# Table 7 picked beside table 6 in a recommendation tower, and the picks spread anew over the layers' items

## The chip, the cores and the metric

The kernel runs on one core of a Trainium2 chip. The metric is the device time of one execution in microseconds (us). Engines are named as in the profile: TensorE (PE, its weight loads PEld), VectorE (DVE), ScalarE (ACT), GpSimd (POOL) and SyncE (SP).

## What is computed

For each of 2048 samples, one row of 128 numbers is looked up in each of 26 tables. Together with the sample's dense features these are 27 vectors; the products of all pairs of them (351) go with the dense features into three layers.

```python
e = jnp.stack([tbl_0[ids[:, 0]], tbl_1[ids[:, 1]], ..., tbl_25[ids[:, 25]]], axis=1)
combined = jnp.concatenate([dense_features[:, None, :], e], axis=1)      # (2048, 27, 128)
interactions = jnp.einsum('bfd,bgd->bfg', combined, combined)            # all pairs, upper triangle kept
h = jnp.concatenate([dense_features, interactions_flat, dense_features], axis=1)
h = jnp.maximum(h @ W_top1 + b_top1, 0.0)                                # 607 -> 512
h = jnp.maximum(h @ W_top2 + b_top2, 0.0)                                # 512 -> 256
y = h @ W_top3                                                           # 256 -> 1
```

Tables 8, 9, 10, 13, 19 and 21 have 1000 rows, tables 0, 1, 6 and 7 (and seven others) 1250, the rest 12500 or 125000.

## The kernel before

The batch is cut into 16 tiles of 128 samples; two tiles are a chunk of 256. For every tile all 26 looked-up vectors and the dense ones must stand in `emb` with the 128 features on the partitions. There are two ways to get them there.

**Gathered** tables (17 of them) go through GpSimd: one indirect DMA for each table and tile (L436) brings 128 rows into a slot of `rows` (five slots, one "unit" of 4, 4, 3, 3 or 3 tables each, `UNIT_SIZES`). TensorE transposes a unit into the bank `unit_ps` (L449), and ScalarE copies it into `emb` (L586). GpSimd may be five units ahead.

**Picked** tables (nine, in five "turns", `TURNS`) are loaded whole into SBUF at the start, cut into 8 or 10 parts of 128 rows. ScalarE rounds each to float32r (L657), and VectorE subtracts to get the rest (L704), so that `halves` holds a high and a low half. A "pick" is one part of one turn for one chunk: VectorE compares the ids of 256 samples for each table of the turn with the part's row numbers (L695 in the first chunk, L698 later) into a slot of `one_hot` (ring of four), and TensorE multiplies high and low half by it (L483): four matmuls of 256 columns where the turn has two tables, two where it has one. Turn 4 has table 6 alone. ScalarE copies a finished turn into `emb` (L619). The ids come as broadcast DMAs on SyncE (L334) into six slots of `ids_sb`, one for each turn and chunk.

When a tile is complete, 64 small products of `emb` with itself (four batches "gram", L466) give the pair products; ScalarE copies them to `stage` (L604), SyncE writes them to a scratch in HBM and reads them back as `raw_pairs` (L293, L297, L306), VectorE splits these into two halves (L721, L723; the "pairs" events k = 0, 1, 2), and the layers (L536) run on them: 16 items of the first layer, 8 of the second, 2 of the third per chunk.

The order of TensorE's, ScalarE's and VectorE's work is one list, `schedule()` (L136). The picks of chunk 0 stand between its units. From tile 1 on, `filler(t)` (L114) gives a slot for each tile: the batches of tile t - 1, picks of the chunk to come, and the items of earlier chunks, and the units of tile t are dealt in between by column counts. In odd slots 22 of the 44 picks of a chunk (`ODD_PICKS`) are merged evenly with the 16 first-layer items, behind the three pairs events; in even slots 12 of the other 22 are merged with the 10 items of the second and third layer, and the rest stands behind them without items. The first three picks of each slot (two in the first) stand ahead of the batches. VectorE builds the one-hot of a pick when the event four picks earlier comes up in the list.

The raw tables share memory at the start: turns 0 and 1 lie in `stage`, turn 2 in the third slot of `emb` (`spare`), turns 3 and 4 in `stage` again, behind the splits of turns 0 and 1 (`STAGED_BEHIND`, waits on `low_split` at L387). SyncE issues in program order: table, ids, table of each turn, then the pair weights (`raw_wp`, into `hidden`), the ids of the next chunk and the other weights (L398 to L402).

Of the kernel before, what the change touches and what calls it, by code (L numbers as in the profile page):

```python
# [36 lines left out]

TURNS = [([8, 9], 8), ([10, 13], 8), ([0, 1], 10), ([19, 21], 8), ([6], 10)]
PICKED = [f for of_turn, _ in TURNS for f in of_turn]
# [7 lines left out]

STAGED = (0, 1)
STAGED_BEHIND = {3: 0, 4: 1}
PART_AT = {f: sum(PARTS_OF[g] for g in PICKED[:n]) for n, f in enumerate(PICKED)}  # L50
ALL_PARTS = sum(PARTS_OF[f] for f in PICKED)
RING = 4
ID_SLOTS = 6


UNIT_SIZES = [4, 4, 3, 3, 3]
NU = len(UNIT_SIZES)
# [20 lines left out]
SCRATCH_DMAS = 2 * MEMBERS  # L78
ODD_PICKS = 22
L1_ITEMS = [(acc, k) for acc, k in MLP_ITEMS if acc < H1_TILES]  # L80
# [33 lines left out]
def filler(t):  # L114

    gram = [("gram", t - 1, b) for b in range(GRAM_BATCHES)]

    if t % 2 == 0:
        picks = [("pick", t // 2, n) for n in range(ODD_PICKS, PICKS)]
        if t < 4:  # L120
            return picks[:3] + gram + picks[3:]
        _, two, three = layers((t - 4) // 2)
        return picks[:3] + gram + merge(picks[3:15], two + three) + picks[15:]
    c = (t + 1) // 2
    picks = [("pick", c, n) for n in range(ODD_PICKS)] if c < CHUNKS else []
    if t == 1:
        return picks[:2] + gram + picks[2:]
    q = (t - 3) // 2
    one, two, _ = layers(q)
    split = [("pairs", q, k) for k in range(PAIR_TILES)]  # L130
    if t == TILES - 1:
        return split + gram + one + two
    return picks[:3] + split + gram + merge(picks[3:], one)


def schedule():  # L136


    out = [("table", n) for n in turn_tables(0)]
    for u in range(NU):  # L140
        out.append(("unit", 0, u))
        if u < NT:
            picks = [("pick", 0, n) for n in range(PICK_END[u - 1] if u else 0, PICK_END[u])]
            tables = [("table", n) for n in turn_tables(u + 1)] if u + 1 < NT else []
            out += picks[:2] + tables + picks[2:]
    out.append(("weights",))
    for t in range(1, TILES):
        items = filler(t)
        total = sum(columns(x) for x in items)
        done, u = 0, 0  # L150
        for x in items:
            out.append(x)
            done += columns(x)
            while u < NU - 1 and done * UNIT_END[-1] >= total * UNIT_END[u]:
                out.append(("unit", t, u))
                u += 1
        out += [("unit", t, v) for v in range(u, NU)]

    out += [("gram", TILES - 1, b) for b in range(GRAM_BATCHES)] + [("write",)]
    one, two, three = layers(LAST_Q)  # L160
    out += layers(LAST_Q - 1)[2] + [("pairs", LAST_Q, k) for k in range(PAIR_TILES)] + one
    out += [("dense",)] + two

    for k in range(PAIR_TILES):
        out += [("pairs", LAST_Q + 1, k), ("sums", k)]
    return out + three + sum(layers(LAST_Q + 1)[1:], [])
# [10 lines left out]
def build(nc, gathered_ids, picked_ids, x_t, x_p, tables, w_pairs, w_dense_a, w_dense_b, b1, w2, b2, w3, eye, row_of, out):  # L177
# [7 lines left out]
    with ExitStack() as ctx:  # L185
        def sb(name, shape, dt=F32):
            return ctx.enter_context(nc.sbuf_tensor(name, shape, dt))
# [14 lines left out]
        one_hot = sb("one_hot", [P, RING, 2 * CHUNK], F32R)  # L202
        stage = sb("stage", [P, sum(PARTS_OF[f] for turn in STAGED for f in TURNS[turn][0]) * DIM])
        raw_pairs = sb("raw_pairs", [PAIR_ROWS, PAIR_TILES, CHUNK])
# [19 lines left out]

        spare = emb[:, EMB_SLOTS - 1].rearrange("d q f s -> d (q f s)")
        raw_tables = []
        for turn, (of_turn, parts) in enumerate(TURNS):
            before = STAGED_BEHIND.get(turn, turn)
            home, base = (stage, PART_AT[TURNS[before][0][0]]) if before in STAGED else (spare, 0)
            for n in range(len(of_turn)):  # L230
                at = (base + n * parts) * DIM
                raw_tables.append(home[:, at:at + parts * DIM])
        wxb_at = 2 * max(PART_KINDS) * DIM
# [92 lines left out]
        def _(sp):  # L326
# [11 lines left out]
            def load_table(n):  # L338
                f = PICKED[n]
                sp.dma_start(raw_tables[n], tables[f].rearrange("(p r) d -> p (r d)", r=PARTS_OF[f])  # L340
                             ).then_inc(table_in[n], 16)
# [43 lines left out]
            for turn in range(NT):  # L385
                if turn in STAGED_BEHIND:
                    sp.wait_ge(low_split, turn_tables(STAGED_BEHIND[turn])[-1] + 1)  # L387
                first, *more = turn_tables(turn)
# [6 lines left out]
                if turn == 2:  # L395
                    for t in range(2):
                        load_x(t)
            sp.dma_start(raw_wp, w_pairs).then_inc(wp_in, 16)  # L398
            load_ids(1, 0)
# [176 lines left out]
        def _(act):  # L576
            def take_unit(t, u):
                n, size = NU * t + u, UNIT_SIZES[u]
                if u == 0:
                    if t == EMB_SLOTS - 1:  # L580
                        act.wait_ge(low_split, turn_tables(2)[-1] + 1)
                        act.wait_ge(dense_summed, 1)
# [267 lines left out]
```

## Time and profile before

| | us |
|---|---|
| median of 3 runs | 383.25 (383.25 to 383.43) |
| the profiled execution | 384.75 |
| its span, first to last instruction | 382.9 |
| TensorE busy | 347.1 (91%) |
| VectorE busy | 235.6 (62%) |
| ScalarE busy | 136.0 (36%) |
| GpSimd busy | 265.9 (69%) |
| mean granted TensorE clock | 0.978 |

The profiled execution took 1.85 us more than its span, and 1.5 us more than the median of the runs. A matmul's record overlaps those beside it, so its cost is read from the distance of starts. All stretches below are in us from the start of the span.

### The profile page before, as it was taken

The numbers are of one execution on the slowest core, as the hardware profiler recorded it, in microseconds if no ns is written. First come the engines' busy times: TensorE is split into PE (matmuls) and PEld (weight loads), VectorE is DVE, ScalarE is ACT, GpSimd is POOL, SyncE is SP. The second block draws the span as 40 slices with busy tenths as digits, with TensorE's granted clock in tenths as the row PEclk, the third lists the DMA queues.
The fourth block names the chain that finished last, engine by engine and source line by source line (L and its number), as shares of the span: only waits on it lengthen the run. The fifth ranks groups of instructions, "written<-read, shape, count | busy, mean of one in ns | idle before, by whom it ended". The sixth has DMA issues, their size and how long they took to land.

```text
span 382.9 us, 9759 instructions
## 1 busy us (share of the span) xinstructions
PE 347.1 (91%) x4144; PEld 321.6 (84%) x4144; DVE 235.6 (62%) x432; ACT 136.0 (36%) x302; POOL 265.9 (69%) x276
## 2 busy tenths in 40 slices
PE   0468866998999999999999999999999999999897
PEld 0467866997998899989998999979987999888786
DVE  2589974694855868477745876586745775530231
ACT  2334230432334332524252334433343334344301
POOL 6788776777777777777777777777777777775000
PEclk9989996999999999999999999999999999999996
DMA  7779553495838682569467443759287332645220
GB/s 179 252 294 250 154 98 91 64 179 138 116 73 170 145 116 56 132 145 119 102 81 196 117 104 72 157 156 118 56 111 172 112 103 63 145 111 116 42 43 0
DMA packets 63365, 47.35 MB, mean 124 GB/s; under 512 B 41733, under 2 KB 57317, under 8 KB 63322
## 3 DMA queue, kind: packets, MB, share of 16 engines
q1 hardware_dynamic: 52360, 28.52, 38.4%
q0 software_dynamic: 8704, 17.84, 17.1%
q10 hardware_dynamic: 2258, 0.37, 0.6%
q8 instruction: 33, 0.54, 0.6%
q14 instruction: 10, 0.08, 0.1%
HBM read 39.33 MB, written 7.36 MB: 122 GB/s over the span
## 4 chain that ended last, share of the span: by engine, by line
PE 54%; POOL 17%; DMA 9%; issue 9%; SPq 5%; DVE 3%; ACT 3%
PE turn_ps L483 23%; POOL rows L436 17%; PE mlp_ps L536 15%; PE gram_ps L466 9%; PE unit_ps L449 5%; DMA rows<-tbl,index 5%; DMA stage<-tbl 2%; SPq L340 2%; DVE halves L704 1%; DVE one_hot L695 1%; DMA raw_pairs<-gram_scratch 1%; SPq L297 1%; SPq L293 1%; DMA gram_scratch<-stage 1%; ACT halves L657 1%
## 5 line engine op out<-in xcount | busy, mean ns | idle before, releaser
L436 POOL DMA_INDIRECT rows<-tbl,index x272 | 265.7, 977 | 85.8 <-issue 78.9
L698 DVE TENSOR_TENSOR one_hot<-ids_sb,row_bank 128x512 fp32r<-128x512 int32 (+1 forms) x308 | 181.9, 623 | 89.0 <-PE turn_ps L483 82.6
L483 PE MATMUL turn_ps<-one_hot,halves 128*128 128x256 f32 x1248 | 207.0, 303 | 15.2 <-DVE one_hot L695 8.9
L483 PEld LDWEIGHTS turn_ps<-one_hot,halves 128*128 128x128 f32 x1248 | 172.9, 193 | 27.0 <-DVE one_hot L695 9.7
L586 ACT COPY emb<-unit_ps 128x384 f32<-128x384 f32 (+1 forms) x80 | 45.7, 571 | 49.8 <-PE unit_ps L449 48.0
L466 PE MATMUL gram_ps<-emb 128*54 128x54 f32 x2048 | 58.3, 214 | 2.9 <-ACT stage L604 1.2
L466 PEld LDWEIGHTS gram_ps<-emb 128*54 128x54 f32 x2048 | 54.1, 130 | 8.0 <-issue 2.5
L449 PE MATMUL unit_ps<-eye_sb,rows 128*128 128x128 f32 x272 | 45.2, 282 | 12.1 <-DMA rows<-tbl,index 12.0
L536 PE MATMUL mlp_ps<-pairs,wp 117*128 117x256 f32 (+1 forms) x288 | 49.1, 287 | 1.0 <-DVE pairs L723 1.0
L619 ACT COPY emb<-turn_ps 128x256 f32<-128x256 f32 (+1 forms) x80 | 25.8, 385 | 67.0 <-PE turn_ps L483 66.2
L536 PE MATMUL mlp_ps<-hidden,w_sb 128*128 128x256 f32 (+3 forms) x180 | 47.5, 370 | 1.9 <-ACT hidden L644 0.6
L604 ACT COPY stage<-gram_ps 118x432 f32<-118x432 f32 x64 | 33.2, 520 | 42.5 <-PE gram_ps L466 36.4
L449 PEld LDWEIGHTS unit_ps<-eye_sb,rows 128*128 128x128 f32 x272 | 32.3, 144 | 15.1 <-issue 11.5
L536 PEld LDWEIGHTS mlp_ps<-pairs,wp 117*128 117x128 f32 x288 | 40.1, 189 | 1.7 <-DVE pairs L723 1.4
L536 PEld LDWEIGHTS mlp_ps<-hidden,w_sb 128*128 128x128 f32 (+1 forms) x180 | 24.5, 179 | 5.7 <-issue 1.8
L644 ACT ACTIVATE hidden<-mlp_ps,b_sb 128x256 f32<-128x256 f32 x28 | 13.3, 475 | 36.8 <-PE mlp_ps L536 35.0
L695 DVE TENSOR_SCALAR one_hot<-ids_sb,row_sb 128x512 fp32r<-128x512 int32 (+1 forms) x44 | 18.3, 467 | 2.7 <-PE turn_ps L483 2.4
L536 PE MATMUL mlp_ps<-x_mlp,wx_sb 128*128 128x256 f32 (+1 forms) x64 | 18.5, 371 | 0.0
L704 DVE TENSOR_TENSOR halves<-stage,halves 128x1024 fp32r<-128x1024 f32 (+1 forms) x7 | 8.7, 1260 | 9.7 <-ACT halves L657 9.7
L721 DVE CAST pairs<-raw_pairs 117x256 fp32r<-117x256 f32 (+1 forms) x27 | 7.6, 282 | 8.6 <-DMA raw_pairs<-gram_scratch 8.6
L744 DVE COPY emb<-mlp_ps 1x256 f32<-1x256 f32 x1 | 0.4, 411 | 18.5 <-PE mlp_ps L536 18.5
L723 DVE TENSOR_TENSOR pairs<-raw_pairs,pairs 117x256 fp32r<-117x256 f32 (+1 forms) x27 | 10.7, 397 | 0.9
(37 smaller groups left out, 63.3 us busy)
## 6 DMA issues: line engine op xcount, KB each, us to landing
ids_sb<-picked_ids SPq DMA_DIRECT2D x32, 256.0 KB, 8.4
gram_scratch<-stage SPq DMA_DIRECT2D x28, 182.2 KB
rows<-tbl,index POOLq DMA_INDIRECT x272
stage<-tbl SPq DMA_DIRECT2D x6, 512.0 KB, 8.9
raw_pairs<-gram_scratch SPq DMA_DIRECT2D x21, 117.0 KB
emb<-tbl SPq DMA_DIRECT2D x2, 640.0 KB, 11.1
gram_scratch<-stage SPq DMA_DIRECT2D x28, 42.2 KB
x_tile<-x_t SPq DMA_DIRECT2D x16, 64.0 KB
```

The source lines that it names most:

```text
L436: nc.gpsimd.indirect_dma_start(out=rows[:, n % ROW_SLOTS, a, :], out_offset=None, in_=tables[f], in_offset=bass.IndirectOffsetOnAxis(ap=in ...
L449: last = nc.tensor.transpose(unit_ps[:, a * TILE:(a + 1) * TILE], rows[:, n % ROW_SLOTS, a, :], eye_sb[:, :])
L466: last = nc.tensor.matmul(gram_ps[n % 2][h * STRIP:h * STRIP + STRIP_COLS, a * STRIP_COLS:(a + 1) * STRIP_COLS], some, some, start=True, s ...
L483: last = nc.tensor.matmul(turn_ps[(NT * c + turn) % 2][:, a * CHUNK:(a + 1) * CHUNK], halves[:, half, at:at + DIM], one_hot[:, (PICKS * c ...
L536: last = nc.tensor.matmul(o, lhs, rhs, start=(k == 0 and i == 0), stop=(k == LAST_K[acc] and i == len(pieces) - 1))
L586: nc.scalar.copy(emb_place(t, PLACE[UNITS[u][0]], size), unit_ps[:, 0:size * TILE].rearrange("d (f q s) -> d f q s", f=size, s=IN_STRIP)). ...
L604: nc.scalar.copy(to[0:USED_ROWS, :, :, q0:q0 + BATCH_GROUPS], gram_ps[n % 2][0:USED_ROWS, 0:BATCH_GROUPS * STRIP_COLS].rearrange("r (q g m ...
L619: last = nc.scalar.copy(emb_place(CHUNK_TILES * c + j, place, size), src[:, :, j])
L644: nc.scalar.activation(h1[:, acc, 0:n], src[:, 0:n], ACT.Relu, bias=b1_sb[:, acc:acc + 1]).then_inc(mlp_taken, 1)
L695: nc.vector.tensor_scalar(one_hot[:, i % RING, 0:size], ids_sb[:, slot, 0:size], row_sb[:, at:at + 1], None, ALU.is_equal).then_inc(one_ho ...
L698: nc.vector.tensor_tensor(one_hot[:, i % RING, 0:size], ids_sb[:, slot, 0:size], row_ps[:, at:at + 1].broadcast_to([P, size]), ALU.is_equa ...
L704: nc.vector.tensor_tensor(table_half(1, n), raw_tables[n], table_half(0, n).bitcast(F32), ALU.subtract).then_inc(low_split, 1)
```

## The change

Table 7 joins turn 4, so all five turns have two tables; 16 tables stay gathered, in four units of 4. `HOMES` now says for each picked table where its raw form lies: tables 8, 9 and 10 in `stage`, 13 in `hidden`, 0 and 1 in `spare`, 19 and 21 in `stage` again, 6 and 7 in `spare` again. The waits on `low_split` move into `load_table`, by table number. `stage` gets smaller (27 parts instead of 32) and `ids_sb` has five slots instead of six, so an ids load waits for the one-hots of the same turn one chunk earlier. In the first chunk the last turn has no unit ahead of it. `ODD_PICKS` goes from 22 to 20. In odd slots each of the three pairs events now stands right ahead of one of the first items, all of it merged with the picks; in even slots all picks but the first three are merged with the items.

```diff
-TURNS = [([8, 9], 8), ([10, 13], 8), ([0, 1], 10), ([19, 21], 8), ([6], 10)]
+TURNS = [([8, 9], 8), ([10, 13], 8), ([0, 1], 10), ([19, 21], 8), ([6, 7], 10)]
...
-STAGED = (0, 1)
-STAGED_BEHIND = {3: 0, 4: 1}
+HOMES = [("stage", 0), ("stage", 8), ("stage", 16), ("hidden", 0), ("spare", 0), ("spare", 10),
+         ("stage", 0), ("stage", 8), ("spare", 0), ("spare", 10)]
+STAGED_BEHIND = {6: 2, 8: 6}
+IN_HIDDEN = 3
+STAGE_PARTS = 27
...
-ID_SLOTS = 6
+ID_SLOTS = 5
-UNIT_SIZES = [4, 4, 3, 3, 3]
+UNIT_SIZES = [4, 4, 4, 4]
...
-ODD_PICKS = 22
+ODD_PICKS = 20
...
-        return picks[:3] + gram + merge(picks[3:15], two + three) + picks[15:]
+        return picks[:3] + gram + merge(picks[3:], two + three)
...
-    return picks[:3] + split + gram + merge(picks[3:], one)
+    first = [x for pair in zip(split, one) for x in pair] + one[PAIR_TILES:]
+    return picks[:3] + gram + merge(picks[3:], first)
...
-    for u in range(NU):
-        out.append(("unit", 0, u))
-        if u < NT:
...
+    for turn in range(NT):
+        if turn < NU:
+            out.append(("unit", 0, turn))
...
             def load_table(n):
                 f = PICKED[n]
+                if n in STAGED_BEHIND:
+                    sp.wait_ge(low_split, STAGED_BEHIND[n])
...
-                if turn in STAGED_BEHIND:
-                    sp.wait_ge(low_split, turn_tables(STAGED_BEHIND[turn])[-1] + 1)
...
+            sp.wait_ge(low_split, IN_HIDDEN + 1)
             sp.dma_start(raw_wp, w_pairs).then_inc(wp_in, 16)
...
-                        act.wait_ge(low_split, turn_tables(2)[-1] + 1)
+                        act.wait_ge(low_split, len(PICKED))
```

SyncE's queue at the start, from the loads of turn 3 on, before:

```order
L340 DMA stage<-tbl 128x1024 [waits low_split]
L334 DMA ids_sb<-picked_ids 128x2x256
L340 DMA stage<-tbl 128x1024
L340 DMA stage<-tbl 128x1280 [waits low_split]
L334 DMA ids_sb<-picked_ids 128x256
L398 DMA hidden<-w_pairs 117x1536
L334 DMA ids_sb<-picked_ids 128x2x256
L402 DMA wx_sb<-w_dense_a 128x512
```

and after:

```order
L345 DMA stage<-tbl 128x1024 [waits low_split]
L337 DMA ids_sb<-picked_ids 128x2x256
L345 DMA stage<-tbl 128x1024
L345 DMA emb<-tbl 128x1280 [waits low_split]
L337 DMA ids_sb<-picked_ids 128x2x256
L345 DMA emb<-tbl 128x1280
L402 DMA hidden<-w_pairs 117x1536 [waits low_split]
L337 DMA ids_sb<-picked_ids 128x2x256 [waits one_hot_ready]
L406 DMA wx_sb<-w_dense_a 128x512
```

Table 6 moved from `stage` to `emb`, behind a later split, table 7 is new behind it, and the weights stand behind both.

TensorE in the second half of an even slot, up to the next tile's batches (the `1x256` rows are the third layer's items), before:

```order
L536 MATMUL mlp_ps<-hidden,w_sb 128x256
L449 MATMUL unit_ps<-eye_sb,rows 128x128 x3
L483 MATMUL turn_ps<-one_hot,halves 128x256 x2
L536 MATMUL mlp_ps<-hidden,w_sb 1x256
L483 MATMUL turn_ps<-one_hot,halves 128x256 x2
L536 MATMUL mlp_ps<-hidden,w_sb 1x256
L483 MATMUL turn_ps<-one_hot,halves 128x256 x16
L449 MATMUL unit_ps<-eye_sb,rows 128x128 x3
L483 MATMUL turn_ps<-one_hot,halves 128x256 x12
L466 MATMUL gram_ps<-emb 54x54 x48
```

and after:

```order
L540 MATMUL mlp_ps<-hidden,w_sb 128x256
L487 MATMUL turn_ps<-one_hot,halves 128x256 x8
L540 MATMUL mlp_ps<-hidden,w_sb 1x256
L487 MATMUL turn_ps<-one_hot,halves 128x256 x8
L540 MATMUL mlp_ps<-hidden,w_sb 1x256
L487 MATMUL turn_ps<-one_hot,halves 128x256 x4
L453 MATMUL unit_ps<-eye_sb,rows 128x128 x4
L487 MATMUL turn_ps<-one_hot,halves 128x256 x12
L470 MATMUL gram_ps<-emb 54x54 x48
```

The run of eight one-table picks (x16) without items is gone; two picks of four matmuls stand between items.

VectorE around the first split of read-back pairs, before:

```order
L698 TENSOR_TENSOR one_hot<-ids_sb,row_bank 128x512 [waits one_hot_used] x6
L721 CAST pairs<-raw_pairs 117x256 [waits pairs_in0]
L723 TENSOR_TENSOR pairs<-raw_pairs,pairs 117x256 [waits pairs_high]
L721 CAST pairs<-raw_pairs 117x256 [waits pairs_in1]
L723 TENSOR_TENSOR pairs<-raw_pairs,pairs 117x256 [waits pairs_high]
L721 CAST pairs<-raw_pairs 117x256 [waits pairs_in2]
```

and after:

```order
L702 TENSOR_TENSOR one_hot<-ids_sb,row_bank 128x512 [waits one_hot_used] x6
L725 CAST pairs<-raw_pairs 117x256 [waits pairs_in0]
L727 TENSOR_TENSOR pairs<-raw_pairs,pairs 117x256 [waits pairs_high]
L702 TENSOR_TENSOR one_hot<-ids_sb,row_bank 128x512 [waits one_hot_used]
L702 TENSOR_TENSOR one_hot<-ids_sb,row_bank 128x512 [waits one_hot_used,ids_in1]
L725 CAST pairs<-raw_pairs 117x256 [waits pairs_in1]
```

One-hots now stand between the parts of the pairs.

## Rows read from the trace of the kernel before

**Rows 1.** The page's busy times: us, share of the span, instructions.

```profile
PE 347.1 (91%) x4144; PEld 321.6 (84%) x4144; DVE 235.6 (62%) x432; ACT 136.0 (36%) x302; POOL 265.9 (69%) x276
```

**Rows 2.** Timeline of GpSimd: start, us, engine, line, operation, [idle before].

```profile
166.56 0.94 POOL L436 DMA_INDIRECT rows<-tbl,index  x1 [0.30 <-issue]
```

**Rows 3.** Waits from 100 to 340 us: us in total, times, longest.

```profile
DVE one_hot L698 <- PE turn_ps L483: 71.7, 123, 3.7
...
PE unit_ps L449 <- DMA rows<-tbl,index: 0.5, 1, 0.5
```

**Rows 4.** Busy time by stretch: from:to, us, engines busy (x instructions), clock, DMA, GB/s.

```profile
46.57:71.65 25.08, 18.99 (x238) 18.48 (x237) 17.73 (x27) 6.39 (x14) 18.43 (x19) 0.86 0.37 84
71.65:86.22 14.57, 14.57 (x214) 13.85 (x214) 10.60 (x23) 6.64 (x16) 10.91 (x13) 1.00 0.80 143
86.22:110.52 24.30, 22.64 (x278) 21.67 (x278) 16.87 (x30) 7.79 (x18) 18.51 (x20) 1.00 0.61 111
110.52:320.31 209.79, 208.53 (x2552) 192.68 (x2551) 141.24 (x251) 79.64 (x185) 158.90 (x168) 1.00 0.58 119
320.31:338.94 18.63, 17.68 (x223) 15.35 (x222) 8.63 (x18) 7.85 (x19) 14.06 (x16) 1.00 0.53 124
```

**Rows 5.** The same view of two slots in the steady part.

```profile
129.96:152.18 22.22, 22.22 (x279) 21.59 (x278) 17.22 (x30) 7.98 (x18) 16.88 (x18) 1.00 0.55 97
...
235.79:255.22 19.43, 19.30 (x234) 16.93 (x233) 10.96 (x22) 7.92 (x19) 14.86 (x16) 1.00 0.65 141
```

**Rows 6.** Timeline of TensorE, 50 to 64 us.

```profile
60.53 1.44 PE L483 MATMUL turn_ps<-one_hot,halves 128*128 128x256 f32 x6 [6.09 <-issue]
```

**Rows 7.** Busy time by stretch, as in Rows 4, around that place.

```profile
58.50:65.50 7.00, 4.97 (x24) 4.97 (x24) 2.96 (x5) 0.52 (x1) 5.00 (x7) 0.51 0.25 64
```

**Rows 8.** The chain that ended last: start, us, what.

```profile
300.64 0.59 PE unit_ps L449 x4
...
318.95 1.43 PE turn_ps L483 x12
```

**Rows 9.** Timeline of TensorE in even slots.

```profile
200.05 0.83 PE L483 MATMUL turn_ps<-one_hot,halves 128*128 128x256 f32 x4
...
200.96 0.82 PE L483 MATMUL turn_ps<-one_hot,halves 128*128 128x256 f32 x4
...
295.89 0.49 PE L449 MATMUL unit_ps<-eye_sb,rows 128*128 128x128 f32 x3
296.23 1.84 PE L483 MATMUL turn_ps<-one_hot,halves 128*128 128x256 f32 x12
```

**Rows 10.** Stretches with ten one-table picks, TensorE's line L483 alone: us, busy.

```profile
42.34:45.40 3.06, 2.88 (x20) 1.00 0.33 90
81.11:84.45 3.34, 3.16 (x20) 1.00 0.86 226
291.45:296.23 4.78, 3.50 (x20) 1.00 0.61 145
```

**Rows 11.** Timeline of VectorE: two splits of 1280 columns, one, and 13 one-hots.

```profile
25.10 2.87 DVE L704 TENSOR_TENSOR halves<-emb,halves 128x1280 fp32r<-128x1280 f32 x2
...
39.09 1.49 DVE L704 TENSOR_TENSOR halves<-stage,halves 128x1280 fp32r<-128x1280 f32 x1 [0.49 <-ACT halves L657]
...
65.28 7.86 DVE L698 TENSOR_TENSOR one_hot<-ids_sb,row_bank 128x512 fp32r<-128x512 int32 x13 [0.24 <-PE turn_ps L483]
```

**Rows 12.** The table loads of line L340, from issue to landing.

```profile
DMA to landing us min/median/max: 4.0/10.0/14.3
```

**Rows 13.** The ids loads issued from 40 to 48 us: durations ns, first and last start.

```profile
L334 SPq DMA_DIRECT2D ids_sb<-picked_ids x4: 433/466/478, 44.0 to 45.5; - x4
```

**Rows 14.** DMA queues from 46 to 58 us: packets, MB, share of 16 engines.

```profile
q1 hardware_dynamic: 878, 0.83, 39.5%
```

**Rows 15.** DMA queues from 58 to 60 us.

```profile
q8 instruction: 1, 0.02, 3.1%
```

**Rows 16.** Waits over the whole span: us in total, times, longest.

```profile
PE gram_ps L466 <- ACT stage L604: 1.2, 1, 1.2
```

More of the change, by code:

```diff
@@ L132, in filler @@
         return split + gram + one + two
-    return picks[:3] + split + gram + merge(picks[3:], one)
+    first = [x for pair in zip(split, one) for x in pair] + one[PAIR_TILES:]
+    return picks[:3] + gram + merge(picks[3:], first)
 def schedule():
     out = [("table", n) for n in turn_tables(0)]
-    for u in range(NU):
-        out.append(("unit", 0, u))
-        if u < NT:
-            picks = [("pick", 0, n) for n in range(PICK_END[u - 1] if u else 0, PICK_END[u])]
-            tables = [("table", n) for n in turn_tables(u + 1)] if u + 1 < NT else []
-            out += picks[:2] + tables + picks[2:]
+    for turn in range(NT):
+        if turn < NU:
+            out.append(("unit", 0, turn))
+        picks = [("pick", 0, n) for n in range(PICK_END[turn - 1] if turn else 0, PICK_END[turn])]
+        tables = [("table", n) for n in turn_tables(turn + 1)] if turn + 1 < NT else []
+        out += picks[:2] + tables + picks[2:]
     out.append(("weights",))
@@ L202, in build @@
         one_hot = sb("one_hot", [P, RING, 2 * CHUNK], F32R)
-        stage = sb("stage", [P, sum(PARTS_OF[f] for turn in STAGED for f in TURNS[turn][0]) * DIM])
+        stage = sb("stage", [P, STAGE_PARTS * DIM])
         raw_pairs = sb("raw_pairs", [PAIR_ROWS, PAIR_TILES, CHUNK])
@@ L225, in build @@
         spare = emb[:, EMB_SLOTS - 1].rearrange("d q f s -> d (q f s)")
+        flat = {"stage": stage, "spare": spare, "hidden": hidden.rearrange("p m n -> p (m n)")}
         raw_tables = []
[L227 to L232, printed above, removed]
+        for f, (home, part) in zip(PICKED, HOMES):
+            raw_tables.append(flat[home][:, part * DIM:(part + PARTS_OF[f]) * DIM])
         wxb_at = 2 * max(PART_KINDS) * DIM
```

## The prediction

> **What bounds the kernel now.** The page's busy shares name two candidates: TensorE at 91% (its weight loads 84%) and GpSimd at 69%, which starts a gather every 0.94 + 0.30 = 1.25 us [rows 1, 2], so 272 of them fill 340 us of the 382.9 us span; it looks like a second bound. The waits say which one decides. Between 100 and 340 us TensorE waited once for gathered rows, for 0.5 us [rows 3]. VectorE, which builds the one-hots, waited 71.7 us for TensorE in that time. So TensorE sets the pace there, the gathers keep up, and VectorE follows.
>
> The stretches between the starts of the product batches ("gram") of successive tiles show the pace [rows 4]. From the fourth tile's batches (110.52 us) to the fourteenth's (320.31 us) five chunks of two tiles take 209.79 us, 41.96 us each: a slot whose picks stand among the second and third layer's items takes 19.43 us ("short slot"), one with the first layer's items 22.22 us ("long slot") [rows 5], TensorE busy in nearly all of it. The early stretches are other: 46.57 to 71.65 us takes 25.08 us with 18.99 busy, although it has no layer items at all. There TensorE stood still for 6.09 us, released by nothing that the profile shows, and ran on at half clock (1.2 GHz) until 65.5 us [rows 6, 7].
>
> **What one piece costs TensorE.** Twelve matmuls of 256 columns, three picks of two tables, take 1.43 us, so a pick of four takes 0.48; four transposes take 0.59, 0.15 each [rows 8]. With a second-layer item between two picks the period is 200.96 - 200.05 = 0.91 us, so the item costs 0.43; a unit of three amid picks costs 296.23 - 295.89 = 0.34 [rows 9]. A pick of one table should cost 0.24, but ten of them (20 matmuls) with two third-layer items and a unit took 4.78 us [rows 10], where 10 x 0.24 + 2 x 0.43 + 0.34 = 3.6. The picks wait there, some 1.2 us in all. VectorE needs 0.60 us for a one-hot of 512 columns when it isn't kept waiting (13 in 7.86 us) [rows 11]; with short picks TensorE comes too close to it.
>
> **The change, stretch by stretch.** Table 7 leaves the gathers: 16 DMAs of GpSimd, 16 transposes, and 16 of ScalarE's 80 copies of gathered rows go. It joins table 6, so 10 one-table picks of each chunk become two-table picks: 20 matmuls more in each of 8 chunks. By the costs above that is 8 x 10 x 0.24 = 19.2 us more for TensorE and 16 x 0.15 = 2.4 less, 16.8 us net. The question is how much of it falls into holes. The sum goes by stretches of [rows 4].
>
> (1) Start to the first batch, 46.57 us. The last turn's tables are now two. ScalarE casts and VectorE splits both before the pick that follows; two such splits took 2.87 us against 1.49 for the one now [rows 11], +1.4, and the copy of x to its tile now stands ahead of the casts, +0.3. The ten picks take 4.8 instead of 3.06 us [rows 10], +1.7; the unit that stood there goes, -0.2. Sum +3.2. Table 6 was loaded right behind table 21; now tables 6 and 7 wait on SyncE until tables 0 and 1 are split, 25.10 + 2.87 = 28.0 us [rows 11], with the pair weights and all weights queued behind them. The casts come up at about 38.1 us, ten us later; the median table load landed 10.0 us after its issue, the slowest 14.3 [rows 12]. I take no wait, and keep 0 to +4 us.
>
> (2) 46.57 to 71.65. Two picks fewer (the odd slots hand two to the even ones), -1.0, a unit less, -0.1. The stop of 6.1 us and the half clock (4.97 us of work at 0.51, so 2.4 lost) [rows 6, 7] are the large term. In 46 to 58 us the DMA table has no packet of code (q8), and one came at 58 to 60 us, right before TensorE moved; four loads of ids had been issued from 44.0 to 45.5 us, and q1 moved 0.83 MB in those 12 us [rows 13 to 15]. My reading: TensorE ran out of code because its fetch stood behind the ids. In the changed kernel a ring of five slots makes these loads wait for the one-hots of the same turn: two can go at 38 to 40 us, the third after the split of the last tables, near 43, the fourth near 48. When TensorE reaches the same place in its code (49 to 50 us) some 512 KB at most are ahead instead of 896 KB. At the 0.07 MB a us of q1 they are through by about 55 us; TensorE, which stood 7.9 us after its first batch began (54.45 - 46.57), would run dry near 57.7. So I take nearly all of the stop gone and leave 0.8. Sum -8.8; bounds -9.6 and -1.1.
>
> (3) 71.65 to 86.22: ten picks and a unit stood in 3.34 us [rows 10] and take 5.1, +1.8; two picks more, +1.0; less a transpose, -0.1. Sum +2.7.
>
> (4) 86.22 to 110.52: two picks fewer, -1.0, a transpose, -0.1; TensorE's wait of 1.2 us for the stage copy, which waited for the scratch writes, goes, since the batch comes 2.7 us later [rows 16]; of the waits for split pairs I take 0.5. Sum -2.8.
>
> (5) 110.52 to 320.31, five chunks. Long slot: 22.22 - 1.1 = 21.1. Short slot: the 4.78 us become 10 x 0.48 + 2 x 0.43 + 0.34 = 6.0, +1.2, two picks more, +1.0, less 0.1: 21.5. VectorE's share of it, 24 one-hots less the four it is ahead, is 20 x 0.60 = 12 us of the 17 outside the batches, so it stays hidden. A chunk takes 42.6 against 41.96, which is 0.3 more than these two slots, so some others were disturbed: +0.6, five times +3.0. Bounds: 41.9 if half of VectorE's gaps elsewhere close too, 43.6 if the ten picks cost their full 2.4.
>
> (6) 320.31 to 338.94, a short slot without the next chunk's picks: +2.1. (7) To the end: a transpose less; where a unit stands right before a batch, TensorE's wait for the copy remains. -0.1.
>
> Sum: 3.2 - 8.8 + 2.7 - 2.8 + 3.0 + 2.1 - 0.1 = -0.7 us. The profiled execution took 384.75 us with its span of 382.9; the same sum gives 384.05, and the median of the runs lies 1.5 us below the profiled time: 382.5. The added 16.8 us thus pay for themselves in two ways only: holes of one-hot building in the short slots (about 8 us), and the early stop (about 8 us). That GpSimd has 20 us less to do is worth next to nothing, since nobody waited for it.
>
> The Trainium skill (Perfetto Trace Analysis, Identifying the Most-Contended Engine) judges TensorE by the busy share of its weight loads, 84% here, and says to optimize the most contended engine first; this change adds 160 loads to it. By that rule alone the time would be 383.25 + 16.8 = 400. The trace agrees that TensorE is the one, but by the sum above about half of the added work has a hole to go to.
>
> **Rivals.** (A) The stop for code comes again at full length, in the same stretch: then term (2) is -1.1 and the time 382.5 + 7.7 = 390.2. For it: the fourth load of ids is now 256 KB instead of 128 and is issued later, nearer to the batches, where TensorE uses up its code fastest, in many short matmuls. Against: half of the bytes are gone by then. It decides from the point at which the fetch is held until some 8 us after the first batch. The skill (Runtime: NRT & Kernel Launch, Instruction fetch mechanics) says that code comes in 16 KiB blocks and that crossing one is mostly hidden; by that rule there is no stop to win back or to keep. The 6.09 us of [rows 6] speak against it. Chance 0.13.
>
> (B) The start runs late: tables 6 and 7 land after their casts are due, or the weights, now queued behind them, hold VectorE's weight split and with it the one-hots: +2 to +5 us, 384.5 to 387.5. For it: the slowest table load of 14.3 us [rows 12]. Against: between 20 and 28 us SyncE's queue now has little to move. Chance 0.17.
>
> (C) The gaps among the ten picks are not VectorE's: third-layer items wait for ScalarE's second-layer copies whatever stands between. Then seven short slots cost +1.2 more each: 391. Against: two-table picks give these copies twice the time. Chance 0.04.
>
> (D) The gathers pace the kernel after all: 16 x 1.25 = 20 us less, 363. Against: the 0.5 us of [rows 3]. Chance 0.03.
>
> (E) More holes close than I count: the stop goes entirely, pairs split one by one take VectorE's waits for their DMA out of the picks' way, and a chunk costs the 41.9 us of the lower bound in (5), -3.5: 378 to 381. Against: VectorE had time to spare in those slots. Chance 0.15.
>
> **How the numbers follow.** Forecast 382.5 us, chance 0.48, own range 380.5 to 384.5, from the small bounds of (1), (2) and (5). It lies on the edge of what a measurement can tell from no change, 382.5 to 384.0: of its 0.48 I give 0.24 to faster, 0.17 to the same and 0.07 to slower. Faster: 0.24 + 0.15 + 0.03 = 0.42. Same: 0.17 + 0.03 from the smallest delays of (B) = 0.20. Slower: 0.07 + 0.14 + 0.13 + 0.04 = 0.38. The range runs from 378.5 to 389.5: it leaves out (C), (D), the longer half of (A) and the far end of (E), 0.16 together.
>
> **What the profile after would show.** Right: first batch at about 49.8 us; no idle TensorE over 1 us from there to 66 us and full clock; long slots near 21.1 and short ones near 21.5 us; GpSimd waiting for TensorE's units for tens of us. Wrong: a wait "issue" of several us on TensorE after 50 us (A); casts of the last tables waiting for their DMA, or a first batch later than 52 us (B); short slots over 22.5 us (C); chunks near 40 us (D).

## The result and the profile after

The changed kernel takes 392.24 us (median of 4 runs, 390.86 to 394.06), the kernel before 383.34 beside it: a ratio of 1.0254, interval 1.0203 to 1.0305. The forecast was 382.5, its range ended at 389.5, so the change made the kernel slower where a small gain was forecast. The profiled execution took 393.28 us with a span of 391.4.

The page's busy times, to be read against [rows 1]:

```profile
PE 363.1 (93%) x4288; PEld 339.2 (87%) x4288; DVE 255.0 (65%) x433; ACT 137.5 (35%) x287; POOL 250.3 (64%) x260
```

TensorE is busy 16.0 us longer, close to the 16.8 us priced for the added matmuls less the transposes (time at half clock counts as busy in both). What stands beside its work in the span shrank only from 382.9 - 347.1 = 35.8 to 391.4 - 363.1 = 28.3 us, and 6.1 of these 7.5 us are the early stop of [rows 6]. That leaves 1.4 us for holes that closed, where the forecast let about 8 us of the new work fall into them.

The busy time by stretch between the first product batches of successive tiles (from:to, us, then busy time of PE, PEld, DVE, ACT and POOL, clock, DMA share, GB/s), as [rows 4] before:

```profile
51.57:68.16 16.59, 16.32 (x228) 15.56 (x229) 15.88 (x25) 6.32 (x13) 12.88 (x13) 1.00 0.41 86
68.16:85.93 17.77, 17.77 (x241) 16.95 (x241) 14.52 (x25) 6.72 (x15) 13.50 (x15) 1.00 0.67 146
85.93:107.72 21.79, 21.47 (x270) 20.63 (x269) 15.85 (x28) 7.78 (x17) 16.31 (x18) 1.00 0.59 109
107.72:326.34 218.62, 216.85 (x2642) 202.55 (x2641) 152.71 (x251) 79.94 (x175) 154.66 (x163) 1.00 0.61 116
326.34:347.91 21.57, 20.52 (x249) 18.42 (x249) 14.11 (x25) 8.06 (x18) 14.29 (x15) 1.00 0.50 119
```

and two slots of the steady part, long and short, as [rows 5]:

```profile
129.60:151.39 21.79, 21.47 (x269) 20.63 (x269) 15.11 (x27) 7.87 (x17) 16.20 (x18) 1.00 0.50 93
151.39:173.28 21.89, 21.89 (x262) 19.87 (x261) 15.41 (x25) 8.12 (x18) 15.13 (x16) 1.00 0.63 141
```

| stretch | before | forecast | after | after less forecast |
|---|---|---|---|---|
| (1) start to first batch | 46.57 | 49.8 | 51.57 | +1.8 |
| (2) | 25.08 | 16.3 | 16.59 | +0.3 |
| (3) | 14.57 | 17.3 | 17.77 | +0.5 |
| (4) | 24.30 | 21.5 | 21.79 | +0.3 |
| (5) five chunks | 209.79 | 212.8 | 218.62 | +5.8 |
| (6) | 18.63 | 20.7 | 21.57 | +0.8 |
| (7) the rest | 43.96 | 43.9 | 43.49 | -0.4 |

The forecast of each is its length before plus the term of the sum. A chunk takes 43.72 us where 42.6 was forecast; the long slot 21.79 for 21.1, the short one 21.89 for 21.5. The differences add up to 9.1 us, and 5.8 of them are in one term.

**The early stop is gone.** TensorE runs from the first batch to 85.93 us at full clock, busy in nearly all of it. The packet of code (q8) that started at 58.2 us in the kernel before, ahead of TensorE's restart, starts at 55.1 here.

**The start.** TensorE's timeline (start, us, line, shape, count, idle before) and the stretch around that place:

```profile
43.08 8.46 PE L487 MATMUL turn_ps<-one_hot,halves 128*128 128x256 f32 x56 [2.65 <-DVE one_hot L699]
```

```profile
43.40:46.80 3.40, 3.40 (x18) 3.40 (x17) 2.57 (x7) 0.67 (x2) 2.48 (x4) 0.50 1.04 313
```

In its last turn TensorE waited 2.65 us for a one-hot, which VectorE built behind the two splits of the last tables; in the kernel before the same wait, behind one split, is 1.04 us (before 41.03 us). The clock then fell to half (1.2 GHz) for 3.4 us, which costs 1.7. VectorE's own timeline shows that no table came late:

```profile
39.73 2.89 DVE L708 TENSOR_TENSOR halves<-emb,halves 128x1280 fp32r<-128x1280 f32 x2 [0.62 <-ACT halves L661]
```

It waited 0.62 us, for ScalarE's casts, and these did not wait for a DMA (two in 2.42 us from 38.43).

**The waits from 100 to 340 us**, as [rows 3] (us in total, times, longest):

```profile
DVE one_hot L702 <- PE turn_ps L487: 68.3, 105, 3.8
...
POOL rows L440 <- PE unit_ps L453: 19.4, 17, 1.4
...
PE mlp_ps L540 <- DVE pairs L727: 1.8, 5, 0.5
```

TensorE has no wait for gathered rows any more, GpSimd waits 19.4 us for TensorE, and a small new wait appears: TensorE for split pairs.

### The profile page after: what moved, and what is told of

Its sections match the earlier page's. It is cut to its first block, busy times and chain, and to the rows that moved or that the text cites. A ratio compares the mean times of both kernels' runs of the same rounds, so it can differ in the third digit from the quotient of the medians.

```text
span 391.4 us, 10001 instructions
## 1 busy us (share of the span) xinstructions
PE 363.1 (93%) x4288; PEld 339.2 (87%) x4288; DVE 255.0 (65%) x433; ACT 137.5 (35%) x287; POOL 250.3 (64%) x260
## 4 chain that ended last, share of the span: by engine, by line
PE 84%; DVE 8%; ACT 2%; DMA 2%; SPq 2%; issue 1%; DVEq 0%
PE turn_ps L487 40%; PE mlp_ps L540 21%; PE gram_ps L470 14%; PE unit_ps L453 6%; DVE one_hot L702 3%; DMA hidden<-tbl 2%; DVE halves L708 2%; SPq L345 2%; DVE pairs L727 1%; ACT halves L661 1%; DVE pairs L725 1%; PE turn_ps L559 1%; DVE one_hot L699 1%; ACT emb L590 1%; ACT emb L623 0%
## 5 line engine op out<-in xcount | busy, mean ns | idle before, releaser
L440 POOL DMA_INDIRECT rows<-tbl,index x256 | 250.1, 977 | 95.4 <-issue 72.4
L702 DVE TENSOR_TENSOR one_hot<-ids_sb,row_bank 128x512 fp32r<-128x512 int32 x308 | 199.3, 684 | 80.1 <-PE turn_ps L487 75.7
L487 PE MATMUL turn_ps<-one_hot,halves 128*128 128x256 f32 x1408 | 222.0, 300 | 9.2 <-DVE one_hot L699 9.0
L487 PEld LDWEIGHTS turn_ps<-one_hot,halves 128*128 128x128 f32 x1408 | 191.1, 195 | 20.5 <-DVE one_hot L699 9.8
L470 PE MATMUL gram_ps<-emb 128*54 128x54 f32 x2048 | 58.2, 215 | 2.0 <-ACT emb L595 1.1
L623 ACT COPY emb<-turn_ps 128x256 f32<-128x256 f32 x80 | 27.7, 405 | 77.4 <-PE turn_ps L487 77.4
L590 ACT COPY emb<-unit_ps 128x512 f32<-128x512 f32 x64 | 41.6, 650 | 36.5 <-PE unit_ps L453 35.0
L453 PE MATMUL unit_ps<-eye_sb,rows 128*128 128x128 f32 x256 | 40.2, 280 | 11.0 <-DMA rows<-tbl,index 11.0
L648 ACT ACTIVATE hidden<-mlp_ps,b_sb 128x256 f32<-128x256 f32 x28 | 13.4, 479 | 41.0 <-PE mlp_ps L540 41.0
L699 DVE TENSOR_SCALAR one_hot<-ids_sb,row_sb 128x512 fp32r<-128x512 int32 x44 | 19.8, 495 | 4.3 <-PE turn_ps L487 3.9
L748 DVE COPY emb<-mlp_ps 1x256 f32<-1x256 f32 x1 | 0.4, 410 | 21.5 <-PE mlp_ps L540 21.5
L652 ACT ACTIVATE hidden<-mlp_ps,b_sb 128x256 f32<-128x256 f32 x14 | 6.6, 474 | 14.1 <-PE mlp_ps L540 14.1
L540 PEld LDWEIGHTS mlp_ps<-x_mlp,wx_sb 128*128 128x128 f32 x64 | 9.8, 189 | 0.5 <-issue 0.4
```

The source lines that it names most:

```text
L440: nc.gpsimd.indirect_dma_start(out=rows[:, n % ROW_SLOTS, a, :], out_offset=None, in_=tables[f], in_offset=bass.IndirectOffsetOnAxis(ap=in ...
L453: last = nc.tensor.transpose(unit_ps[:, a * TILE:(a + 1) * TILE], rows[:, n % ROW_SLOTS, a, :], eye_sb[:, :])
L470: last = nc.tensor.matmul(gram_ps[n % 2][h * STRIP:h * STRIP + STRIP_COLS, a * STRIP_COLS:(a + 1) * STRIP_COLS], some, some, start=True, s ...
L487: last = nc.tensor.matmul(turn_ps[(NT * c + turn) % 2][:, a * CHUNK:(a + 1) * CHUNK], halves[:, half, at:at + DIM], one_hot[:, (PICKS * c ...
L540: last = nc.tensor.matmul(o, lhs, rhs, start=(k == 0 and i == 0), stop=(k == LAST_K[acc] and i == len(pieces) - 1))
L590: nc.scalar.copy(emb_place(t, PLACE[UNITS[u][0]], size), unit_ps[:, 0:size * TILE].rearrange("d (f q s) -> d f q s", f=size, s=IN_STRIP)). ...
```

## The experiments

Four theories were open at first; a fifth, G (the gathers are the next bound), came with the last two runs. P: the parts of the pairs, now one by one among the one-hots, cost TensorE time in each long slot. T: TensorE pays for each added matmul; the hole assumed in the short slots was mostly the price of the third layer's items. Its rival, V: VectorE, with more to do in a short slot, sets its length. C: the early stop is TensorE's fetch of code held behind the loads of ids, so it can be taken away from the kernel before and be put into the one after. Each ratio is to the kernel before, run beside it. The slots that the edits touch number six of each kind: those that start with the third to the thirteenth tile's batches (every second one, long), and with the fourth to the fourteenth's (short).

### The kernel after, its pairs split in front again

```diff
-    first = [x for pair in zip(split, one) for x in pair] + one[PAIR_TILES:]
-    return picks[:3] + gram + merge(picks[3:], first)
+    return picks[:3] + split + gram + merge(picks[3:], one)
```

> The changed kernel with the three splits of read-back pairs put ahead of the batches again, as before. Theory P (a split part that stands among the one-hots makes TensorE wait for it at the item behind it, once in each long slot): the 0.95 us pick ahead of a first-layer item goes, long slots fall from 21.79 to about 21.3 us, seven of them, 392.2 - 3 = 389. Rival V (VectorE is too close to TensorE in the whole slot, wherever the splits stand): slots stay within 0.1 us and the time stays at 392.

389.17 us (386.44 to 395.52), ratio 1.0089 (1.0051 to 1.0128). The same long slot:

```profile
129.88:151.17 21.29, 21.29 (x269) 20.67 (x269) 15.58 (x27) 7.98 (x17) 16.11 (x18) 1.00 0.62 94
```

Same matmuls, and TensorE never idle: 21.24 to 21.33 us a long slot against 21.79, short slots unchanged at 21.89. Six long slots at 0.5 to 0.55 make 3.0 to 3.3 us, and the medians lie 3.1 us apart. P holds. The profiled execution was the slowest of the ten, 395.52 us; behind the last tile's first batch it took 31.86 us at a mean clock of 0.73, where the kernel after took 27.02 at 0.87. So the slots are compared, and not the spans.

The kernel after, as here:

```profile
136.72 1.28 DVE L702 TENSOR_TENSOR one_hot<-ids_sb,row_bank 128x512 fp32r<-128x512 int32 x2
137.92 0.29 DVE L725 CAST pairs<-raw_pairs 117x256 fp32r<-117x256 f32 x1
138.24 0.42 DVE L727 TENSOR_TENSOR pairs<-raw_pairs,pairs 117x256 fp32r<-117x256 f32 x1
```

A part takes VectorE 0.74 us (137.92 to 138.66), and TensorE meets it right away:

```profile
137.77 0.63 PE L487 MATMUL turn_ps<-one_hot,halves 128*128 128x256 f32 x4
...
138.72 0.62 PE L540 MATMUL mlp_ps<-pairs,wp 117*128 117x256 f32 x3 [0.32 <-DVE pairs L727]
```

My reading of why, which no run isolates: VectorE builds one-hots ahead of TensorE; in front of the batches it can spend that lead on the pairs while TensorE does the batches, which need no VectorE. Among the items the matmul that wants the part comes just behind.

### The kernel before with pairs split as after

```diff
-    return picks[:3] + split + gram + merge(picks[3:], one)
+    first = [x for pair in zip(split, one) for x in pair] + one[PAIR_TILES:]
+    return picks[:3] + gram + merge(picks[3:], first)
```

> The kernel before with only the pairs events moved: each of the three splits right ahead of one of the first items, merged with the picks. Theory P (a split part among the one-hots costs TensorE some 0.5 us in each long slot): long slots rise from 22.22 to 22.7 us, 383.3 + 3 = 386. Rival: VectorE has 70 narrow one-hots here and is further ahead, so the place costs nothing and the time stays within 1 us of 383.

388.59 us (386.26 to 394.3), ratio 1.0107 (1.006 to 1.0153). A long slot, and TensorE's waits for pairs over the whole span:

```profile
132.57:155.90 23.33, 22.56 (x279) 21.73 (x278) 16.92 (x30) 8.08 (x18) 17.64 (x19) 1.00 0.45 93
```

```profile
PE mlp_ps L537 <- DVE pairs L724: 5.4, 7, 0.9
```

That part of the change, alone, costs 1.1 us a long slot here, against 22.22 in [rows 5] (1.0 in the mean of the steady part): twice what it costs in the kernel after. The long slot of the latter has two picks less to serve, which may be why; that wasn't tried.

### The kernel after without table 7's matmuls in the last turn

```diff
-                for a, f in enumerate(of_turn):
+                used = of_turn[:1] if turn == NT - 1 else of_turn
+                for a, f in enumerate(used):
```

(and the same name in the `stop` condition). What VectorE builds stays as it is.

> The changed kernel, but TensorE leaves out table 7's matmuls in turn 4 (the kernel computes nothing for table 7); VectorE still builds the wide one-hots. Theory T (TensorE sets the pace, every matmul of the added picks is paid): 160 x 0.119 = 19 us less if no hole waits behind them, 373 to 376; short slots fall by 10 x 0.24 = 2.4 us from 21.89 to 19.5 or a little more. Rival V (the wide one-hots pace the short slots): VectorE's 0.60 to 0.69 us for each of the ten picks remains, and a short slot stays above 21 us, the time above 386.

380.35 us (376.92 to 383.83), ratio 0.988 (0.982 to 0.9941). A short slot:

```profile
148.62:168.28 19.66, 19.57 (x241) 17.47 (x241) 14.79 (x25) 8.13 (x18) 14.78 (x17) 1.00 0.71 140
```

21.89 - 19.66 = 2.23 us for ten picks: near the full 10 x 0.24, where the forecast had the short slot pay 1.2. Long slots of the steady part stay at 21.78. T holds in the slots with items, six times 2.23 = 13.4 us; the medians lie 11.9 us apart, less than the 16 to 19 expected. Ten picks in the start save 2.1 more. Two stretches gave nothing. Stretch (3), where no items stand between the picks, takes 17.71 us for 17.77; and the slot behind it grows from 21.79 to 23.87, with a new wait of 1.64 us for gathered rows.

### The kernel after with half-width one-hots in the last turn

```diff
-                size = len(of_turn) * CHUNK
+                size = (1 if turn == NT - 1 and c > 0 else 2) * CHUNK
```

> The changed kernel, but from the second chunk on VectorE builds turn 4's one-hots for one table only, 256 columns instead of 512 (table 7's picks then use stale columns); TensorE does all its matmuls. Theory T: the time stays within 1 us of 392. Rival V: 70 one-hots x 0.27 us = 19 us of VectorE's time go, and where they paced TensorE the short slots fall by up to 1 us each, 385 or less.

394.83 us (390.37 to 399.09, four runs too far apart for a ratio; the profiled one took 392.54). A short slot:

```profile
150.75:172.65 21.90, 21.90 (x262) 19.89 (x261) 13.28 (x25) 8.11 (x18) 16.50 (x18) 1.00 0.71 145
```

VectorE has 2.1 us less to do (15.41 in the kernel after, 13.28 here) and the slot is as long as it was. V falls for the slots with items. In stretch (3), without items, it holds in part: 17.05 us for 17.77 with the narrow one-hots.

### The kernel before with its one-table picks spread

```diff
-        return picks[:3] + gram + merge(picks[3:15], two + three) + picks[15:]
+        return picks[:3] + gram + merge(picks[3:], two + three)
```

> The kernel before with only the even slots' picks spread over all items of the second and third layer, nine tables picked. Theory H (of the prediction: about 1.2 us of waits for one-hots sit in the run of one-table picks of each short slot, and go when items stand between): short slots fall from 19.43 to about 18.4 us, seven of them, 383.3 - 7 = 376. Rival L (most of that was the third-layer items' own cost, about 0.7 us each instead of 0.43): short slots fall by 0.2 to 0.6 us, 379.5 to 382.

383.8 us (379.09 to 386.15), ratio 0.9964 (0.9919 to 1.0008). A short slot:

```profile
151.80:170.61 18.81, 18.71 (x234) 16.61 (x234) 11.80 (x23) 8.04 (x19) 14.24 (x16) 1.00 0.65 142
```

Against 19.43 in [rows 5], the spread takes 0.62 us out: I take it as the size of the hole among the ten one-table picks, half of the 1.2 in the forecast. The short slot of the kernel after is then the sum of measured parts: 18.81 + 2.23 + two picks 1.0 - a transpose 0.15 = 21.9. The whole kernel gains less than six times 0.62 = 3.7 us, and the interval of its ratio includes 1: neither the 376 of theory H nor the 379.5 to 382 of its rival came. A new wait comes up from 100 to 340 us:

```profile
PE unit_ps L449 <- DMA rows<-tbl,index: 2.6, 2, 1.8
```

Its longest part stands in the long slot from 295.76 us, which takes 24.27 us where the kernel before took 22.31.

### The kernel after with one more gather per tile

```diff
+                nc.gpsimd.indirect_dma_start(
+                    out=extra_row[:, :], out_offset=None, in_=tables[GATHERED[0]],
+                    in_offset=bass.IndirectOffsetOnAxis(ap=index[:, t, 0:1], axis=0),
+                ).then_inc(extra_in, 16)
```

> The changed kernel with one gather more in each tile, into a buffer that nobody reads: GpSimd has its 272 gathers again and 16 x 1.25 = 20 us more to do. Theory T: GpSimd had time to spare (it waited 20.6 us for TensorE's units), the time stays within 1.5 us of 392. Rival D (the gathers still set part of the pace, so the change's saving there is real): 5 to 20 us slower, 397 to 412.

392.39 us (390.56 to 395.43), ratio 1.0146 (1.0094 to 1.0199). GpSimd's wait for TensorE over the whole span:

```profile
POOL rows L442 <- PE unit_ps L462: 1.2, 4, 0.3
```

It falls from 20.6 us to 1.2, and the slots stay at 21.8 to 22.1 and 21.9 but for one of 23.01. The gathers that the change saves are worth next to nothing in the kernel after.

### The kernel before with three loads of ids held

```diff
+                            if t == 1 and turn == 2:
+                                sp.wait_ge(gram_taken, GRAM_BATCHES)
```

stands ahead of the load: the second chunk's ids of turns 2 to 4 come with the end of the first tile's batches, and only turn 1's ahead of them.

> The kernel before with one wait more on SyncE: the second chunk's ids of turns 2, 3 and 4 are issued only when the first tile's four batches are done, at about 51 us instead of 44.5 us. Theory C (TensorE's stop at 54.4 us is its code fetch held behind the four ids loads): the stop of 6.1 us and the half clock behind it go, 383.3 - 8 = 375 to 377. Rival X (the stop has another cause that this doesn't touch): it stays at about 54 us and the time at 383.

382.95 us (380.32 to 389.04), ratio 0.997 (0.9928 to 1.0012), where theory C had 375 to 377. The first two slots:

```profile
47.71:65.01 17.30, 17.30 (x239) 16.61 (x238) 17.11 (x27) 6.47 (x14) 13.17 (x13) 1.00 0.44 101
65.01:85.85 20.84, 17.31 (x214) 16.39 (x213) 11.11 (x23) 6.66 (x16) 15.88 (x17) 0.84 0.57 141
```

The slot of [rows 4] falls from 25.08 to 17.30 us, with TensorE never idle: the stop is gone. The next one grows from 14.57 to 20.84, with a wait for gathered rows and half clock behind it:

```profile
75.19 0.90 PE L451 MATMUL unit_ps<-eye_sb,rows 128*128 128x128 f32 x3 [3.53 <-DMA rows<-tbl,index]
```

Another pair of ids loads stands ahead of it, which the kernel before has too, at 71.47 us:

```profile
64.78 0.95 SPq L334 DMA_DIRECT2D ids_sb<-picked_ids  x2
```

From 66 to 73 us the gathers' queue (q0) moved 31 packets, one gather's worth (8704 packets for 272), though GpSimd went on starting one every 1.25 us, and the ids' queue (q1) moved 470. My reading: TensorE, without its stop, comes there earlier, and GpSimd has fewer gathers in hand to bridge such a delay.

### The kernel after with its ids in a burst

```diff
+                            if t == 1 and turn == 1:
+                                sp.wait_ge(one_hot_ready, PICKS)
```

> The changed kernel with one wait more on SyncE: the second chunk's ids of turns 1 to 4 are issued together, once all one-hots of the first chunk are built, near 49 us. Theory C: 1 MB of ids is then ahead of the fetch, the stop comes back with 3 to 7 us and half clock behind it, 392.2 + 5 to 9 = 397 to 401. Rival X: no stop before 70 us, the time stays at 392.

The edit is on SyncE alone; TensorE's instructions stay as they are. 399.67 us (398.66 to 401.15), ratio 1.0427 (1.0366 to 1.0488). SyncE's issues of ids, TensorE's timeline, and the slot:

```profile
46.99 1.92 SPq L337 DMA_DIRECT2D ids_sb<-picked_ids  x4
```

```profile
65.14 2.08 PE L489 MATMUL turn_ps<-one_hot,halves 128*128 128x256 f32 x9 [10.06 <-issue]
```

```profile
49.35:76.56 27.21, 17.15 (x229) 16.58 (x229) 15.90 (x25) 6.25 (x13) 17.31 (x18) 0.81 0.48 81
```

The stop is back, 10.06 us long, and half clock behind it. From 46 to 62 us no packet of code (q8) starts, while q1 moves 1.06 MB; one starts between 62 and 63 us, where q1 ends (packets, MB, share of 16 engines):

```profile
q8 instruction: 1, 0.02, 6.4%
```

By the trace's packet records it starts at 62.88 us and TensorE moves at 65.14; in the kernel before the two are 58.22 and 60.53, the same 2.3 us apart. C holds in both directions: with four loads of ids right ahead of the first batches TensorE stops, without them it doesn't. That code is what it lacked is a reading, of these packets' times.

### The kernel after once more

> The changed kernel once more, unaltered, beside those variants that are compared with it. Between 390 and 394 us; long slots 21.8 and short ones 21.9 us by every theory.

392.57 us (390.06 to 393.64), ratio 1.0189 (1.0126 to 1.0251), with slots of 21.77 to 21.84 and 21.89 us, as in the first profile (one of 22.07 us is gone). The first batch came at 50.68 us. The ratio of the same kernel thus moved by 0.0065, 2.5 us, from one round of runs to another. It is slower both times; what single edits cost is read from the slots.

### Two versions of the kernel before, ids spread, and picks spread too

```diff
+                            if t == 1 and turn > 1:
+                                sp.wait_ge(one_hot_ready, PICKS + (6, 13, 22)[turn - 2])
```

> The kernel before with the second chunk's ids of turns 2, 3 and 4 issued one at a time, each when so many one-hots of that chunk are built (6, 13, 22). Theory C with the gathers as the next bound (the burst holds both TensorE's code and the gathers; put later as a whole it only moved the stop to the gathers): no stop over 1.5 us between 50 and 85 us, the fourth tile's batches start at about 103 to 105 us instead of 110.5, and what follows is bounded by gathers 1.25 us apart, so half of that comes back: 378 to 380.5. Rival X (any stop that is taken away returns as a wait for gathers at once, since GpSimd issues them at a fixed pace): the third tile's batches again start at 86 us or later, and the time stays within 1 us of the kernel before.

382.53 us (379.54 to 387.87), ratio 0.9933 (0.9892 to 0.9974): 0.7% faster than the kernel before, short of the 378 to 380.5 expected. Four slots:

```profile
47.88:65.18 17.30, 17.30 (x239) 16.60 (x238) 17.12 (x27) 6.45 (x14) 13.18 (x13) 1.00 0.49 99
65.18:81.46 16.28, 14.77 (x214) 13.86 (x213) 10.77 (x23) 6.73 (x16) 12.28 (x13) 1.00 0.82 144
...
105.47:128.74 23.27, 21.16 (x235) 18.22 (x234) 10.99 (x22) 7.90 (x19) 17.79 (x19) 0.93 0.65 141
```

The fourth tile's batches begin at 105.47 us instead of 110.52, five us gained; but the slot there takes 23.27 us where a short one takes 19.43. With the spread picks on top:

> The kernel before with both the ids issued one at a time and the even slots' picks spread over all items. TensorE then needs about 41.0 us for a chunk and GpSimd 34 x 1.25 = 42.5 us. Theory G (GpSimd's gathers are the next bound right behind TensorE): chunks approach 42.5 us, waits of TensorE for gathered rows of 5 us or more in all, the time equals that of the kernel with the ids alone within 1 us. Rival: TensorE alone sets the pace, then the time is 4 us lower, 375.

382.67 us (379.08 to 388.04), ratio 0.9945 (0.9905 to 0.9985): nothing more, although two gains were added. TensorE's waits for gathered rows, ids spread, and then both edits, over the whole span:

```profile
PE unit_ps L451 <- DMA rows<-tbl,index: 15.1, 3, 11.6
```

```profile
PE unit_ps L451 <- DMA rows<-tbl,index: 20.6, 9, 11.4
```

The first 11 us are the start's. The rest grows: from 46 us on it is 3.5 in two waits, and 9.2 in eight. Between the fourth and the fourteenth tile's batches a chunk takes 42.5 us with the ids spread (the slot of 23.27 among them) and 42.3 with both edits, against 41.96 in the kernel before: TensorE is there earlier and gets no faster pace. Theory G holds: a chunk there needs 34 gathers of 1.25 us, 42.5 us. GpSimd, with a lead from the start, kept up, and whatever TensorE gains spends that lead. The last gather of the kernel before:

```profile
351.03 0.94 POOL L436 DMA_INDIRECT rows<-tbl,index  x1 [0.30 <-issue]
```

The first one starts at 2.80 us, so the 271 steps between take 1.285 us in the mean, with a single pause of GpSimd longer than 0.6 us on the way. The last tile's batches begin 4.8 us after that last gather. In the kernel before GpSimd thus had hardly more time to spare than TensorE. In the four versions meant to be faster the last gather starts at 348.28 to 350.62 us. In the kernel after it starts at 344.82, and GpSimd paused 17 times for about 1.2 us.

## Why the prediction was wrong

Point by point:

- **What bounds the kernel: right for the kernel after.** TensorE set the pace there (one gather more a tile changed nothing), and its busy time grew by 16.0 us for 16.8 priced. In the kernel before it did not set it alone (see the last point).
- **(5) five chunks, +3.0: the step that failed.** Measured +8.8. It was mis-sized in two places. The long slot was to fall by 1.1 us and fell by 0.43. The parts of the pairs moved among the one-hots had no price in the sum, and they cost 0.5 to 0.55 us of the 0.67 missing (measured by putting them back); the text gave them only a chance to help, in rival E, and b_pairs_split shows that they hurt in the kernel before as well. The other 0.1 to 0.2 us stay open. The short slot was to grow by 2.1 and grew by 2.46: the hole among the one-table picks is 0.62 us, not 1.2. The 1.2 was a remainder, and the price subtracted for the third layer's items was taken from a second-layer item between two picks. The rows of the kernel after show their own:

```profile
168.55 0.59 PE L540 MATMUL mlp_ps<-hidden,w_sb 128*1 128x256 f32 x2
169.07 1.21 PE L487 MATMUL turn_ps<-one_hot,halves 128*128 128x256 f32 x8
170.21 0.59 PE L540 MATMUL mlp_ps<-hidden,w_sb 128*1 128x256 f32 x2
```

  From item to item 170.21 - 168.55 = 1.66 us, of which the eight matmuls of two picks are 0.95 by [rows 8]: the item costs 0.71, not 0.43. With it the ten picks of [rows 10] should take 10 x 0.24 + 2 x 0.71 + 0.34 = 4.16 of their 4.78, which leaves 0.62, the figure that the spread took out. Term (6) is a short slot too, and missed by 0.8.
- **(1) the start, +3.2: short by 1.8.** The extra split and the copy were priced at 1.4 + 0.3, and the wait grew by 2.65 - 1.04 = 1.6: right. What had no term is the half clock behind that wait. From its end to the first batch the kernel after took 51.57 - 43.08 = 8.49 us; in a_ids_burst, with the same matmuls, the same 2.65 us wait and full clock, it is 7.01, and the first batch comes at 49.35, where 49.8 was forecast. That is 1.5 of the 1.8 us; the rest was there already at 36.95 us. The half clock isn't the change's for certain: in after_again it comes in the turn before, from 35.1 us, with the first batch at 50.68.
- **(2) the early stop, -8.8: right** in cause and in size (-8.5). Rival A fell. It is no merit of picking table 7, but of the ids' loads, which wait for the ring of five slots and stand apart, from 38.95 to 49.6 us: one wait on SyncE takes the stop out of the kernel before, another puts it into this one. In the kernel before most of what that wins is lost again to waits for gathers (384.3 us to 382.53); in the kernel after the burst costs 7.4.
- **(3), (4):** +3.2 and -2.5 for +2.7 and -2.8. (4) holds the parts of the pairs, without which it takes 21.24. (3) has no items between its picks; there VectorE's wide one-hots are part of the length (17.05 us with narrow ones), which the sum left out.
- **Rival B** had the start late, but by tables or weights that came late, which no row shows. **Rival C** named 391 us, near the result, by 1.2 more in each of seven short slots for the third layer's items waiting for ScalarE (six slots hold such items, so by its own price it is 389.7). Half of the gap did belong to these items, as their own price (the rows above show no wait); but the slots have 0.4 more each, not 1.2, so the result lies there by another sum. **Rival E** fell with the holes. **Rival D** fell: sixteen more gathers changed nothing in the kernel after.
- **The range:** the upper bound of (5), 43.6 us a chunk, was made from the short slot alone (by the text's prices it is 42.6 + 1.2 = 43.8); a chunk took 43.72. With 0.55 for the pairs in the long slot, known only from the runs, the bound of 43.6 would have been 44.15, and the range's end 2.8 us further up, 392.3.
- **GpSimd's 20 us "worth next to nothing":** right in the kernel after, but the reason given, that nobody waited for it, was too easy. In the kernel before the gathers needed 0.5 us a chunk more than TensorE, and GpSimd started them from 2.80 to 351.03 us with one pause of 1.0 us; versions that speed TensorE up there run into them at once. A wait of 0.5 us told that GpSimd kept up, and not by how little.

The prediction quotes a rule (the Trainium skill, Perfetto Trace Analysis, Identifying the Most-Contended Engine) and takes it to mean 400 us, with all 16.8 us of added work on top. The added work did come nearly all on top: 8.8 us in the chunks, 5.0 in the start (1.5 of it by the clock), 2.9 and 3.2 in the stretches around them, and the early stop and stretch (4) took 11.0 back.

The other page (the Trainium skill, Runtime: NRT & Kernel Launch, Instruction fetch mechanics) has crossings from one block of code to the next mostly hidden. The runs agree for nearly the whole span, where 33 packets of code come before and 34 after and no other stop is put down to them, and disagree with it at one place, where a burst of ids is ahead: 6.09 us before, 10.06 when the burst was put in.

## What to carry to other kernels

Price an item in the pattern that stands there, from the start of one to the start of the next; a hole that is only the remainder of a sum takes up every error of the prices in it, and an experiment that closes it (spread the work) measures it. Give a price to each part of a change, also to one that only moves instructions of an engine with time to spare: what counts is how soon behind it the bound engine wants the result. And when the engine that sets the pace is made faster, compute the period of the next one first, here 42.5 us against 41.96. GpSimd's busy share of 69% hid that it had no pause to give: 0.30 us stood between any two of its gathers.

## What the runs showed of the hardware

Behind four loads of ids, issued in a row by SyncE, TensorE stopped for 6 and 10 us, and a packet of code came only when they were through; spreading them over the picks removed the stop (17.30 us for 25.08). Two such loads ahead of the gathers went with a wait of 3.53 us for gathered rows. Around each of these stops TensorE ran at half clock: a mean of 0.86 over the slot in the kernel before, 0.84 and 0.81 in the two versions. A wait of 2.65 us at the start was followed by half clock in the kernel after, and in a_ids_burst the same wait was not. And a third-layer item of one output column costs TensorE 0.71 us between picks, more than a second-layer item of 128 (0.43).
